# Loads of the previous batch's attention output issued behind the third query store

**Trace summary.** How to read it: one execution, slowest core, us unless ns; L and a number is a source line. 1 busy time by engine, 2 the same in 40 slices (tenths; PEclk the granted TensorE clock), 3 DMA queues, 4 the chain that set the end, 5 groups by cost and what they waited for, 6 DMA issues and landing times. The chain is left out here.

```text
span 2764.1 us, 41665 instructions
## 1 busy us (share of the span) xinstructions
PE 2594.6 (94%) x14444; PEld 2026.9 (73%) x14444; DVE 1722.9 (62%) x3488; ACT 1309.2 (47%) x2952; POOL 1056.3 (38%) x938
## 2 busy tenths in 40 slices
PE   4789998889999889999999998999999999799999
PEld 2445443467778678888888876888888888577777
DVE  3575656168777565666566656666666666577775
ACT  2355546322222366566666655666665666232221
POOL 2112122175333344444444423445444443473322
PEclk7789999899999999999999999999999999899999
DMA  4335242310000110111000110111001100300000
GB/s 151 109 87 140 62 120 62 86 73 1 1 0 1 63 31 9 38 38 38 30 18 27 38 39 1 39 39 38 30 8 38 38 23 1 120 1 16 16 15 16
DMA packets 113463, 117.42 MB, mean 42 GB/s; under 512 B 6244, under 2 KB 85988, under 8 KB 113316
## 3 DMA queue, kind: packets, MB, share of 16 engines
q1 hardware_dynamic: 112448, 115.51, 13.8%
q10 hardware_dynamic: 900, 0.40, 0.1%
HBM read 92.09 MB, written 22.68 MB: 42 GB/s over the span
## 5 line engine op out<-in xcount | busy, mean ns | idle before, releaser
L2018 POOL TENSOR_TENSOR rope_straight<-rope_straight,rope_crossed 128x512 f32<-128x512 f32 x160 | 207.1, 1294 | 526.7 <-DVE rope_crossed L1802 526.7
L592 POOL TENSOR_TENSOR f_hidden_low<-f_hidden,f_hidden_high 128x256 fp32r<-128x256 f32 x224 | 183.4, 839 | 401.6 <-ACT f_hidden_high L532 401.4
L1820 DVE TENSOR_TENSOR o_low<-o_sum,o_high 128x512 fp32r<-128x512 f32 x128 | 88.6, 692 | 316.7 <-ACT o_high L1998 316.4
L1029 DVE TENSOR_REDUCE a_max<-a_work 128x1 f32<-128x384 f32 (+3 forms) x352 | 205.7, 636 | 112.6 <-PE a_work L917 111.0
L1912 ACT ACTIVATE probs<-probs,exp_bias 128x256 f32<-128x256 f32 (+1 forms) x512 | 240.2, 470 | 3.3 <-DVE exp_bias L1785 3.2
L1154 ACT ACTIVATE a_probs<-a_scores 128x512 f32<-128x512 f32 x320 | 173.9, 597 | 142.3 <-PE a_scores L939 71.8
L1917 ACT ACTIVATE probs<-probs,exp_sum_inverse 128x256 f32<-128x256 f32 (+1 forms) x512 | 205.1, 471 | 32.4 <-DVE exp_sum_inverse L1790 32.4
L1923 ACT CAST q_high<-rope_straight 128x512 fp32r<-128x512 f32 x128 | 79.4, 621 | 295.4 <-POOL rope_straight L2018 295.4
L532 ACT CAST f_hidden_high<-f_hidden 128x512 fp32r<-128x512 f32 x112 | 69.5, 620 | 308.7 <-PE f_acc L296 169.7
L1622 PE MATMUL w_sum<-o_high,wo_high 128*128 128x512 f32 x512 | 203.5, 397 | 8.7 <-DVE xt L1827 4.8
L1622 PE MATMUL w_sum<-o_high,wo_low 128*128 128x512 f32 x512 | 202.7, 396 | 0.0
(11 more groups left out here) (240 smaller groups left out, 7537.5 us busy)
## 6 DMA issues: line engine op xcount, KB each, us to landing
a_queries<-a_q_stacked SPq DMA_DIRECT2D x16, 1024.0 KB, 6.2
wq_raw<-in_L_attn_b_wq SPq DMA_DIRECT2D x32, 512.0 KB, 3.7
wo_raw<-in_L_attn_b_wo SPq DMA_DIRECT2D x16, 1024.0 KB, 6.5
a_q_stacked<-a_q_part_high SPq DMA_DIRECT2D x32, 256.0 KB
f_w_raw<-in_L_ffn_w SPq DMA_DIRECT2D x14, 512.0 KB, 10.1
f_w_raw<-in_L_ffn_w2t SPq DMA_DIRECT2D x14, 512.0 KB, 10.9
a_q_stacked<-a_q_part_low SPq DMA_DIRECT2D x16, 256.0 KB
wkv_raw<-in_L_attn_b_wk SPq DMA_DIRECT2D x16, 256.0 KB, 6.5
```

Source lines behind the costliest of these rows:

```text
L592: e.tensor_tensor(hl[:, j % 2, cols], hm[:, cols], f32(hh[:, j % 2, cols]), ALU.subtract).then_inc(hl_ready, 1)
L1029: e.tensor_reduce(mx[:, t % 2, to:to + nh], bank, AX.X, ALU.max).then_inc(work_free[k], 1)
L2018: e.tensor_tensor(ra[:, slot], ra[:, slot], rb[:, slot], ALU.add).then_inc(roped, 1)
```

**Old kernel.**

- time, median of 3 runs: 2760.01 us (2758.48 to 2765.83)
- the profiled execution's own time: 2765.83 us
- its span: 2764.1 us
- TensorE busy: 2594.6 us (94%)
- VectorE busy: 1722.9 us (62%)
- ScalarE busy: 1309.2 us (47%)
- GpSimd busy: 1056.3 us (38%)
- mean granted clock: 0.963

**Computes.**

```python
x = x + attn_a(layernorm(x)); x = x + ffn(layernorm(x))
x = x + attn_b(layernorm(x)); x = x + ffn(layernorm(x))

def attn_a(h):                                # h: 4 x 512 x 512
    qkv = h @ Wqkv                            # 32 query heads, 1 key, 1 value head of 16
    scores = einsum('bqhd,bkd->bhqk', q, k) * 16 ** -0.5
    scores = where(causal, scores + alibi, -1e30)
    probs = softmax(scores)
    return einsum('bhqk,bkd->bqhd', probs, v).reshape(4, 512, 512) @ Wo
```

**Change tried.** In the batches 1 to 3 of the first attention, SyncE issued the eight transfers of `load_out` for the batch before directly behind `store_inverses`. Now they come behind `send_queries(b + 1, 2)`, the three stores of the third query part, and ahead of `send_queries(b + 1, 3)`. In batch 3 there are no further queries to send, and in batch 0 nothing to load, so the order is other than before in batches 1 and 2 only.

```diff
                 if b:
                     send_max(b, 2)
                     store_inverses(b - 1)
-                    for m in range(DT):
-                        load_out(b - 1, m)
                 if more:
                     send_queries(b + 1, 2)
                 if b == 0:
                     send_max(0, 2)
+                for m in range(DT) if b else ():
+                    load_out(b - 1, m)
                 if more:
                     send_queries(b + 1, 3)
                     queries_stored(b + 1)
```

**Outcome.** Slower: a run takes 0.64% more time than it did.

The changed kernel is slower: 2779.37 us, median of 5 (2772.59 to 2781.36), beside 2758.48 us before (median of 5). The ratio is 1.0064, 95% interval 1.0042 to 1.0087; 0.64% of 2758.5 us is 17.7 us. Three more executions of the changed kernel, the profiled one of 2770.34 us among them, took 2768.80 to 2774.16 us. A second measurement, made with the experiments, gave 1.0054 (1.0037 to 1.0070), 15 us.

What follows compares the result with a forecast made beforehand. TensorE, working a fixed list and waiting for what its next step lacks, was to lose 4.5 to 5 us in each of batches 1 and 2: +9.5 us, nothing against it, giving 2769.5 us, between 2763.5 and 2775.5.

Steps and rivals of the forecast that it cites:

- The move makes the query stores no earlier.: First attention, batch 1: third query part's stores wait for VectorE's subtraction until 245.54 us, so moving the loads gains them nothing.
- The loads are issued some 10 us later.: SyncE's loads of the previous batch's output, issued from 237.51 us, move to about 247.5, before the fourth query part.
- The stores ahead of the loads cost 1 to 2 us more.: SyncE's queue: the loads now queue behind 768 KB of query stores, estimated at 1 to 2 us more.
- TensorE's first multiplication with Wo waits 3 us, with the queueing 4.5.: GpSimd's subtractions end near 266.0 instead of 262.48; TensorE's Wo at 263.18 waits 3 us, 4.5 with queueing.
- The sum holds waits only, 4.5 to 5 us a batch.: Batches 1 and 2: the overlapping delays of Wo and of the maxima cost 4.5 to 5 us each, +9.5 in all.
- The query loads move by 4 to 5 us.: Fourth part's stores follow 2 MB of loads; query loads at 258.90 move to 263 or 264, delaying the maxima.
- The two delays overlap and don't add.: The late Wo and SyncE's late maxima, about equal, overlap to 4.5 to 5 us a batch.
- Batch 2 costs the same as batch 1.: The 4.5 to 5 us worked out for batch 1 is taken for batch 2; batches 0 and 3 keep their order.
- The other side: the wait for Wo merely replaces the later wait for the maxima.: Rival: TensorE's wait replaces later ones on maxima and exponentials; 1 to 2 us a batch, near 2763 us; within 0.3%: 0.36.

**Why the prediction had the direction right and the size wrong.**

The forecast was 2769.5 us, 9.5 above the 2760.0 known then, and at most 2775.5. The changed kernel took 2779.37, 17.7 us (0.64%) above the kernel before by the ratio; a second measurement gave 0.54%, 15 us. Two traces of the changed kernel are compared with the one of the kernel before, batch 1 and batch 2 each counted from SyncE's load of the exponentials' sums.

**The main cause** is where 2 MB of loads stand in SyncE's queue. Behind the third part's query stores they bring the previous batch's output late (its first product 14.3 us in batch 1, its last low part 6.7 us), and ahead of the fourth part's stores they keep these from landing, so that the next batch's query loads start 7.9 us late. TensorE runs a fixed order and meets one delay or the other; in the changed kernel it met the late output and then, late itself, no wait for the queries. Each is enough alone: with all transfers in their old places and only the products held back, as far as in the slower trace of the changed kernel, the kernel took 1.0067 of the time before; with the loads in their old place and their bytes read once more at the new one, into DRAM, it took 1.0053. Both together, the changed kernel, 1.0064 and 1.0054. The late output costs partly by waits and partly because TensorE runs its steps around them at a lower clock.

Point by point:

- *The move makes the query stores no earlier.* Right: in batch 1 they start 26.1 and 26.0 us after the load of the sums, since VectorE's subtraction allows them no sooner. There was nothing to gain.
- *The loads are issued some 10 us later.* Right, 10.0 us in batch 1.
- *The stores ahead of the loads cost 1 to 2 us more.* This is the first step that failed: the term was mis-sized, and the prediction named no row for it. From the first load's issue to the first product it took 9.05 us in place of 4.75, 4.3 us more; in batch 2, 9.08 in place of 5.01. With the loads held for the same condition but issued ahead of the stores it took 5.28. The Trainium skill, "DMA: Bandwidth & Descriptors", section "Queues, rings and completion order", says that each of the 16 engines consumes its descriptors in ring order; by that rule loads stand behind stores issued just before, and the 9.05 against 5.28 us agree. The term alone doesn't make the miss: with the loads ahead of the stores the kernel still took 1.0051 of the time before, by the other path.
- *TensorE's first multiplication with Wo waits 3 us, with the queueing 4.5.* Too small: it starts 6.1 us late in batch 1 and 5.1 in batch 2, and in the second trace 7.2 and 9.9. The forecast had watched only the wait at Wo, which is 2.45 us. The other part comes ahead of it: ScalarE makes the copies of the output in one order with the exponentials, waited 2.97 us for the first product, and TensorE stood 2.68 us for the exponential behind.
- *The sum holds waits only, 4.5 to 5 us a batch.* This is the second step that failed: a term for TensorE's clock was missing, without a reason given. It is worked out below.
- *The query loads move by 4 to 5 us.* In batch 1 they moved 7.9, in batch 2 5.0, in the second trace 8.9 and 9.8. SyncE waited 10.0 us for the stores to land instead of 5.1. That it is the bytes: with the repeated traffic it waited 9.8, with an eighth of the bytes in as many transfers 5.0. With an eighth of the bytes the query loads still came 2.1 and 0.9 us late, counted from the moment at which VectorE had the third part ready.
- *The two delays overlap and don't add.* Right: the late output alone and the traffic alone cost 0.67% and 0.53%, both together 0.54% to 0.64%.
- *Batch 2 costs the same as batch 1.* Not in one trace (+2.9 against +8.5), more nearly in the other (+7.8 against +10.9).
- *The other side: the wait for Wo merely replaces the later wait for the maxima.* It didn't. In batch 2 TensorE waited 2.70 us for the maxima before and 2.85 us after, since SyncE sends them behind the late query loads, so they moved by as much as TensorE did. Where only the products were held back and SyncE was on time, that wait did go, so in the changed kernel it was the late transfers that kept it.

**What had been put at nothing: the clock.** From the load of the sums to the first multiplication with Wo, TensorE does the same work in every trace, 274 to 277 recorded instructions. Its idle and its busy time in that part, in us, batch 1 / batch 2, from the view by windows (with the products held back less, the last low part was ready at 46.7 / 46.4, with more at 51.4 / 51.5, before at 43.0 / 41.1):

| kernel | idle ahead of Wo | busy ahead of Wo |
|---|---|---|
| before | 2.5 / 2.5 | 41.2 / 39.4 |
| changed | 7.1 / 5.4 | 42.8 / 41.5 |
| changed, second trace | 5.2 / 7.1 | 45.7 / 44.6 |
| only the bytes repeated | 2.5 / 2.5 | 38.5 / 39.7 |
| only the products held back, less | 4.2 / 4.2 | 43.8 / 43.6 |
| only the products held back, more | 6.5 / 6.5 | 45.0 / 45.1 |

Where the output is late, the same work takes longer, at a lower granted clock: 41.5 to 45.7 us at 0.83 to 0.93, where all traces with the output on time show 38.5 to 41.2 us at 0.92 to 1.00. It is plainest with the products held back more (0.83) and least so in batch 2 of the changed kernel's first trace. Over both stretches together TensorE's idle time rose by 7.1 us in the first trace of the changed kernel and 9.5 in the second, no more than the 9.5 of the forecast; its busy time rose by 4.3 and 9.2. So what the forecast lacked lies in the busy time. That the waits came out near the forecast is partly luck: its queueing term was too small, and the wait for the exponential was not in it. With only the bytes repeated the cost is all waiting: 10.0 us more idle and 0.2 more busy.

One such place is at Wo. TensorE was busy 1.65 us in the 4 us ahead of it, and the granted clock fell just after the wait, to the 1.2 GHz level. The view by windows of the changed kernel (stretch, length, busy time of PE, PEld, DVE, ACT, POOL, clock, DMA share, GB/s):

```profile
256.00:260.00 4.00, 1.65 (x16) 0.41 (x8) 2.49 (x4) 1.80 (x4) 4.00 (x5) 1.00 0.29 89
260.00:261.00 1.00, 0.90 (x4) 0.80 (x5) 0.00 (x0) 0.00 (x0) 1.00 (x2) 1.00 1.15 346
261.00:264.00 3.00, 3.00 (x9) 2.35 (x8) 0.00 (x0) 0.00 (x0) 2.79 (x3) 0.51 1.21 293
```

The multiplications with Wo took 0.63 us there in place of 0.39, and all twelve 4.42 us (260.10 to 264.52) in place of 2.85: 1.6 us. In batch 2 of that trace they ran at full clock. In batch 2 of the second trace the low clock came ahead of Wo, behind a wait of 3.33 us for an exponential:

```profile
377.98 1.28 PE L931 MATMUL a_scores<-a_queries,a_keys 64*128 64x512 f32 x2 [3.33 <-ACT a_probs L1154]
```

```profile
378.00:382.00 4.00, 3.78 (x17) 1.25 (x17) 1.29 (x2) 1.63 (x4) 1.83 (x2) 0.57 0.53 187
```

The Trainium skill, "TensorE: Matmul & The Clock Gate", section "What's actually happening", has it that "the default state is throttled, and activity releases the throttle"; by that rule a delay of TensorE can cost again behind itself, and the 0.51 and 0.57 behind these waits agree.

**What stays open.** The two stretches hold 11.4 us of the cost in one trace and 18.6 in the other; the timed cost is 15 to 17.7. For the kernels that isolate one part the stretches hold less than the timing, most clearly with an eighth of the bytes: 2.6 us against 7.5. All these differences are against one trace of the kernel before, an execution of 2765.83 us, 7.3 above that kernel's median. Ahead of batch 1, where nothing was changed, it took 219.5 us, and all other traces 210.3 to 215.2; TensorE was busy 159.5 us there at a mean clock of 0.81, and 152.5 us at 0.85 in the first trace of the changed kernel, with 1019 recorded matmuls in both. That is also why TensorE's busy time over the whole span did not rise. From the third load of the sums to the end it took 2318.4 us before and 2320.2 to 2321.0 in all the others. Whether these 2 us belong to the change or to that one execution isn't settled. Nor is why the low clock takes more in one batch than in another.

**What to carry to other kernels.**

Before a transfer is moved behind another, look at whether the one in front is held by its own data: if it is, the move only delays. Then count the bytes on both sides of the new place: here 768 KB of stores issued in the 2 us ahead of a load put its use off by 4.3 us, and the loads in turn put off what came behind them, though SyncE issued them in an idle gap. Follow every engine that holds the late data's consumer in one order with other work, here ScalarE's exponentials behind its copies, and not only the last wait. And compare TensorE's busy time for the same work as well as its waits: here 4.3 of 11.4 and 9.2 of 18.6 us were slower running.

**What the runs showed of the hardware that had not been expected.**

- 768 KB of stores issued in the 2 us ahead of a load raised the time to its tile's use from 4.75 to 9.05 us; 2 MB of loads ahead of 768 KB of stores raised SyncE's wait for these from 5.1 to 10.0 us. Eight transfers of 32 KB in their place raised it not at all (5.0).
- One wait of 2.45 us, in a stretch where TensorE was busy for 1.65 of 4 us, was followed by about 3 us at a granted clock of 0.51, with matmuls of 0.63 in place of 0.39 us. Another of 1.39 us was followed by full clock.
- With GpSimd's products held back and nothing else changed, TensorE took 45.0 and 45.1 us for the work ahead of Wo that had taken 41.2 and 39.4, beside 4.0 us more of waiting.
